# Products of f32 values with one plain f32 matmul in place of three f32r ones, in a four-layer graph network on one core

## The chip, the core and the metric

The kernel runs on one core of a Trainium2 chip. A core has a matrix engine (TensorE, called PE in the profile; its weight loads are PEld), VectorE (DVE), ScalarE (ACT), GpSimd (POOL), a queue that issues transfers (SyncE, SP), an on-chip memory (SBUF) and the banks in which matmuls leave their results (PSUM). The engines run side by side, each through its own list of instructions in order, and they meet only at semaphores. The metric is the device time of one execution in microseconds (us); lower is better.

## The reference, cut to what matters

`x` has 8 batches of 1024 nodes with 128 channels; `adj` is 1024 x 1024.

```python
h = jnp.maximum(_layernorm(x, axis=-1), 0.0)
x = x + _L0_gnn_ref(h, adj, L0_gnn_W, L0_gnn_b)
h = jnp.maximum(_layernorm(x, axis=-1), 0.0)
x = x + _L1_gnn_ref(h, adj, L1_gnn_w, L1_gnn_a_src, L1_gnn_a_dst)
h = jnp.maximum(_layernorm(x, axis=-1), 0.0)
x = x + _L2_gnn_ref(h, adj, L2_gnn_g_w, L2_gnn_g_b, L2_gnn_weight, L2_gnn_bias)
h = jnp.maximum(_layernorm(x, axis=-1), 0.0)
x = x + _L3_gnn_ref(h, adj, adj, L3_gnn_weight_1)
...
# layer 0: normalised adjacency, then a product of each row with W
out = jnp.einsum('nm,bmc->bnc', A_norm, x)
out = jnp.einsum('bnc,oc->bno', out, W) + b
...
# layer 1: graph attention
h = jnp.einsum('bnf,fo->bno', x, w)
e_src = jnp.einsum('bno,o->bn', h, a_src)
e_dst = jnp.einsum('bno,o->bn', h, a_dst)
e = jax.nn.leaky_relu(e_src[:, :, None] + e_dst[:, None, :], negative_slope=NEG_SLOPE)
alpha = jax.nn.softmax(jnp.where(mask, e, -jnp.inf), axis=-1)
out = jnp.einsum('bij,bjo->bio', alpha, h)
...
# layer 2: res = si + sj + relation * w_r + g_b; again a row product at the end
agg = jnp.einsum('bij,bjd->bid', res, inputs)
return agg @ weight + bias
```

Layer 3 applies `adj` three times to the batches and mixes the results with `weight_1`.

## The kernel before

A matmul here multiplies f32 numbers. The kernel mostly does that with f32r, a reduced form of f32: a tensor is split into a high part and a low part (`_hi`, `_lo`), and a product is three f32r matmuls, high by low, high by high and low by high. `product()` issues these three (lines 1424 to 1426). A high part is a copy by ScalarE; the low part is a subtraction by VectorE or GpSimd.

Layers 0 to 2 go through a pipeline over the 8 batches. Iteration `t` works on several batches at once: the attention of batch t-1, the projection and the scores of batch t, layer 2 of batch t-2, layer 0 of batch t+2. The order of the work on each engine is written out by hand in `iteration(t)`, with a `fill()` before it and a `drain()` for the last batches behind it; the drain also begins layer 3. After the drain come the three applications of `adj` in layer 3 (line 1583), 320 us of the span.

The steps of a batch `b` that the change and the prediction speak of:

- `l0_propagate` and `l2_propagate` multiply by the adjacency, 512 columns at a time, in f32r (lines 1402 to 1411). The result of half `h` lies in one of two PSUM banks (`side0`, `side1`; the tables `SIDE_STEPS` and `SIDE_BANK` say who takes which when).
- ScalarE copies it to `ot_hi` (`evacuate_hi`, line 609), VectorE subtracts to get `ot_lo` (`evacuate_lo`, line 969), and the bank is free only after that.
- `rows_out` (steps `L0w`, `L2w`) multiplies each of the 8 blocks of 128 rows by a 128 x 128 weight: 3 matmuls of 128 columns for each block.
- `l1_turn` (step `hT`) transposes the normalised rows; ScalarE and VectorE split them into `u_hi` and `u_lo`. `l1_project` (`h1_0`, `h1_1`, `h1_2`) multiplies the 8 blocks with `w`, to which the two attention vectors are added as columns (130 columns). `l1_rows` (`D0`, `D1`) makes the row of `e_dst`, spread over all partitions, from `u` with 3 matmuls of 512 columns for each half.
- `leaky` (line 997) and `score` (line 1006) on VectorE, and `exponential` (line 645) on ScalarE make one of 8 tiles of 128 x 1024 probabilities in `tm`; `turn_p` (line 1373) transposes it into `tr`; `pt_high` (ScalarE, line 653) and `pt_low` (VectorE, line 1014) split it into `pt_hi` and `pt_lo`.
- `attend` (line 1495) sums probabilities times `h`: for a pair of tiles 8 blocks x 3 matmuls of 256 columns. `turn_back` (`BT`) turns the sum back, `residual1` adds it.
- `split_u2` puts the normalised rows of layer 2 into the buffer `u`, which `hT` of a later batch also uses.
- `l2_spread` (line 1546) is written as two matmuls of plain f32 values, 128 columns each.

```python
def product(dst, l_hi, l_lo, r_hi, r_lo):
    nc.tensor.matmul(dst, l_hi, r_lo, start=True, stop=False)
    nc.tensor.matmul(dst, l_hi, r_hi, start=False, stop=False)
    return nc.tensor.matmul(dst, l_lo, r_hi, start=False, stop=True)
```

## Time and profile before

| | |
|---|---|
| median of 3 runs | 861.13 us (858.05 to 861.57) |
| the profiled execution, its own time | 862.26 us |
| its span | 860.4 us |
| TensorE busy | 797.1 us (93%) |
| VectorE busy | 551.5 us (64%) |
| ScalarE busy | 387.0 us (45%) |
| GpSimd busy | 225.4 us (26%) |
| mean granted clock of TensorE | 0.95 of full speed |

The span is what the profile covers; 1.9 us of the execution's own time lie around it. Busy shares are means over the whole span, which has parts of a different kind: loading and fill up to 102 us, the iterations up to 440 us, the drain up to about 540 us, layer 3 after that.

### The profile page before, as it was taken

How to read it: one execution, taken by the hardware profiler on the slowest of the kernel's cores; microseconds unless marked ns; L12 is line 12 of the kernel's file. 1: busy time of each engine (PE TensorE's matmuls, PEld its weight loads, DVE VectorE, ACT ScalarE, POOL GpSimd, SP SyncE). 2: the span in 40 equal slices, each digit the busy share in tenths (PEclk: the TensorE clock that was granted, in tenths of full speed). 3: DMA queues.
4: the chain of work that ended last, by engine and by line, in shares of the span. 5: the costliest groups of instructions: out<-in, count | busy, mean ns of one | idle time of the engine just before them, and what ended most of it. 6: DMA issues, size and time to landing. Idle time of an engine off the chain costs nothing.

```text
span 860.4 us, 13013 instructions
## 1 busy us (share of the span) xinstructions
PE 797.1 (93%) x4513; PEld 690.3 (80%) x4513; DVE 551.5 (64%) x1435; ACT 387.0 (45%) x794; POOL 225.4 (26%) x385
## 2 busy tenths in 40 slices
PE   4597888999999999999889698999999999999998
PEld 4486788988988889988888686788888888888886
DVE  4534888898998999989989986742233543222211
ACT  5433667565755675647662657521121542111100
POOL 2441223634343435353151354200101110000000
PEclk7597699999999999999989799999999999999999
DMA  7010020100111011000100121030000001000011
GB/s 264 8 50 26 1 74 1 50 26 24 49 49 31 18 49 50 27 25 26 50 1 27 45 99 50 1 108 15 1 1 12 25 26 37 1 1 0 1 50 49
DMA packets 24020, 31.09 MB, mean 36 GB/s; under 512 B 1312, under 2 KB 18720, under 8 KB 23968
## 3 DMA queue, kind: packets, MB, share of 16 engines
q1 hardware_dynamic: 23968, 30.41, 10.2%
q8 instruction: 30, 0.49, 0.2%
q14 instruction: 22, 0.18, 0.1%
HBM read 17.83 MB, written 12.58 MB: 35 GB/s over the span
## 4 chain that ended last, share of the span: by engine, by line
PE 74%; DVE 9%; issue 8%; POOL 5%; ACT 2%; DMA 1%; SPq 1%; DVEq 0%; POOLq 0%; ACTq 0%
PE tr L1583 30%; PE side L1402 7%; PE side L1409 7%; PE side L1411 7%; PE pv_bank L1495 4%; PE tr L1373 3%; DVE tm L997 2%; PE side L1424 2%; PE side L1426 2%; PE side L1425 2%; POOL g_lo L474 2%; DVE xb L1092 2%; PE tr L1424 1%; PE tr L1426 1%; PE tr L1425 1%
## 5 line engine op out<-in xcount | busy, mean ns | idle before, releaser
L1583 PE MATMUL tr<-uu_hi,at_lo 128*128 128x512 f32 x384 | 149.9, 390 | 0.0
L1583 PE MATMUL tr<-uu_lo,at_hi 128*128 128x512 f32 x384 | 149.5, 389 | 0.0
L1583 PE MATMUL tr<-uu_hi,at_hi 128*128 128x512 f32 x384 | 149.4, 389 | 0.0
L709 ACT ACTIVATE uu_hi<-v 128x512 fp32r<-128x512 f32 x32 | 20.2, 632 | 153.2 <-DVE v L1153 153.2
L1153 DVE TENSOR_TENSOR v<-tr,v 128x512 f32<-128x512 f32 x32 | 22.1, 692 | 104.2 <-PE tr L1583 104.2
L1006 DVE CUSTOM_DVE_ANT_0 tm<-mask,tm 128x1024 f32<-128x1024 bf16 x64 | 86.5, 1367 | 0.5
L1373 PE MATMUL tr<-ident,tm 128*128 128x128 f32 x512 | 72.3, 291 | 15.1 <-DVE pt_lo L1014 8.9
L645 ACT ACTIVATE tm<-tm,dm 128x1024 f32<-128x1024 f32 x64 | 73.5, 1149 | 25.0 <-DVE dm L1006 23.2
L1583 PEld LDWEIGHTS tr<-uu_lo,at_hi 128*128 128x128 f32 x384 | 72.1, 188 | 14.9
L1583 PEld LDWEIGHTS tr<-uu_hi,at_lo 128*128 128x128 f32 x384 | 72.1, 188 | 14.9
L1583 PEld LDWEIGHTS tr<-uu_hi,at_hi 128*128 128x128 f32 x384 | 72.1, 188 | 14.9
L997 DVE SCALAR_TENSOR_TENSOR tm<-d_row,s_col 128x1024 f32<-128x1024 f32 x64 | 81.5, 1293 | 2.5 <-PE tr L1373 2.0
L653 ACT ACTIVATE pt_hi<-tr 128x1024 fp32r<-128x1024 f32 x64 | 64.5, 1023 | 29.8 <-PE tr L1373 29.6
L1014 DVE TENSOR_TENSOR pt_lo<-tr,pt_hi 128x1024 fp32r<-128x1024 f32 x64 | 76.1, 1208 | 2.2 <-ACT pt_hi L653 2.1
L1495 PE MATMUL pv_bank<-pt_lo,h_hi 128*128 128x256 f32 x256 | 75.1, 293 | 0.0
L1373 PEld LDWEIGHTS tr<-ident,tm 128*128 128x128 f32 x512 | 61.3, 150 | 16.7 <-issue 9.7
L1495 PE MATMUL pv_bank<-pt_hi,h_hi 128*128 128x256 f32 x256 | 73.0, 285 | 0.0
L1495 PE MATMUL pv_bank<-pt_hi,h_lo 128*128 128x256 f32 x256 | 72.9, 285 | 0.0
L294 POOL TENSOR_TENSOR lt<-st 128x8 f32<-128x8 f32 x32 | 8.0, 250 | 220.1 <-issue 113.1
L1402 PE MATMUL side<-at_lo,g_hi 128*128 128x512 f32 x128 | 54.0, 422 | 12.3 <-POOL g_lo L474 12.3
L1409 PE MATMUL side<-at_hi,g_hi 128*128 128x512 f32 x128 | 55.3, 432 | 0.0
L1402 PE MATMUL side<-at_lo,u 128*128 128x512 f32 x128 | 52.1, 407 | 0.8 <-POOL u L494 0.6
(173 smaller groups left out, 1872.2 us busy)
## 6 DMA issues: line engine op xcount, KB each, us to landing
a_nat<-in_adj SPq DMA_DIRECT2D x8, 512.0 KB, 8.2
x_scratch<-xa SPq DMA_DIRECT2D x8, 512.0 KB, 4.6
xb<-x_scratch SPq DMA_DIRECT2D x8, 512.0 KB, 3.3
x_scratch<-xb SPq DMA_DIRECT2D x8, 512.0 KB, 2.6
xg<-x_scratch SPq DMA_DIRECT2D x8, 512.0 KB, 5.7
out<-xg SPq DMA_DIRECT2D x16, 256.0 KB, 2.3
xc<-in_x SPq DMA_DIRECT2D x7, 512.0 KB, 3.9
tm<-in_x SPq DMA_DIRECT2D x1, 512.0 KB, 9.4
```

The costliest lines, as they stand in the source:

```text
L645: nc.scalar.activation(tm[:, i % 4, :], tm[:, i % 4, :], ACT.Exp, bias=dm[:, i:i + 1], scale=-1.0, accum_out=rsum[:, i:i + 1]).then_inc(ex ...
L653: nc.scalar.activation(pt_hi[:, p % 2, :, a * P:(a + 1) * P], tr[a][:, :].rearrange("p (k i) -> p k i", i=P), ACT.Copy).then_inc(p_hi, 1)
L997: nc.vector.scalar_tensor_tensor(out=tm[:, i % 4, :], in0=d_row[:, :], scalar=s_col[:, i:i + 1], in1=d2_row[:, :], op0=ALU.add, op1=ALU.ma ...
L1006: nc.vector.tensor_tensor_reduce(tm[:, i % 4, :], mask[:, i, :], tm[:, i % 4, :], -1.0, 3.4e38, ALU.add, ALU.min, dm[:, i:i + 1]).then_inc ...
L1014: nc.vector.tensor_tensor(pt_lo[:, p % 2, :, cols], tr[a][:, :].rearrange("p (k i) -> p k i", i=P), pt_hi[:, p % 2, :, cols].bitcast(f32), ...
L1373: return nc.tensor.transpose(dst, src, ident[:, :])
L1402: nc.tensor.matmul(bank[:, :], hi(j), at_lo[:, j, cols], start=(j == 0), stop=False, skip_group_check=True)
L1409: nc.tensor.matmul(bank[:, :], hi(j), at_hi[:, j, cols], start=False, stop=False, skip_group_check=True)
L1411: last = nc.tensor.matmul(bank[:, :], lo(j), at_hi[:, j, cols], start=False, stop=(j == T - 1), skip_group_check=True)
L1424: nc.tensor.matmul(dst, l_hi, r_lo, start=True, stop=False)
L1495: last = nc.tensor.matmul(dst, w[:, block_], m[:, p % 2, j, :], start=(j == 0 and w is h1_hi and m is pt_lo), stop=(j == T - 1 and w is h1 ...
L1583: last = nc.tensor.matmul(ring[n % 4][:, :], w[:, j, i * P:(i + 1) * P], m[:, j, :], start=(j == 0 and w is at_lo), stop=(j == T - 1 and m ...
```

## The change

Five things are changed.

1. `rows_out` and `l1_project` use one plain f32 matmul for each block, from unsplit tensors (`ot0`, `ot2`, `h1t`, and weights `w0t`, `w2r`, `w1a`). So ScalarE's copy alone empties the bank (`evacuate`), and `evacuate_lo` is gone.
2. `l1_rows` no longer multiplies: for each half it transposes four blocks, made of the column of `e_dst` in `h1s` spread to 128 columns. It therefore waits for `h1s`.
3. The turned rows of layer 1 have a buffer of their own (`h1t`), so `u` belongs to layer 2 alone, and layers 0 and 2 have `ot0` and `ot2` apart.
4. For the last batch (`split(b)` is false for b = 7) the probabilities are not split: ScalarE writes `pt_full`, VectorE has no `pt_low`, `split_h1` and `h1_low` fall away, and `attend` is 8 plain f32 matmuls of 256 columns for each pair.
5. The orders of `fill`, `iteration` and `drain` on every engine, and the tables of the two banks, are written anew; the rolled loop covers one iteration less.

```diff
             @for_batches
-            def evacuate_hi(b, step, h, dst, done):
-                if step == "hT" and exists(b - 3):
-
-                    wait(act, *filled("L2p1", b - 3))
-                    wait(act, moments_done, b - 2)
+            def evacuate(b, step, h, dst):
                 k, n = side(f"{step}{h}", b)
                 act.wait_ge(side_full[k], n + 1)
                 nc.scalar.activation(dst[:, h * HALF:(h + 1) * HALF], side_bank[k][:, :],
-                                     ACT.Copy).then_inc(done, 1)
+                                     ACT.Copy).then_inc(side_free[k], 1)
...
-                nc.scalar.activation(pt_hi[:, p % 2, :, a * P:(a + 1) * P],
+                dst, done = (pt_hi, p_hi) if split(b) else (pt_full, p_out[a])
+                nc.scalar.activation(dst[:, p % 2, :, a * P:(a + 1) * P],
...
-            @for_batches
-            def evacuate_lo(b, step, h, hi, lo, hi_done):
-
-                k, n = side(f"{step}{h}", b)
-                dve.wait_ge(hi_done, 2 * b + h + 1)
-                cols = slice(h * HALF, (h + 1) * HALF)
-                nc.vector.tensor_tensor(lo[:, cols], side_bank[k][:, :], hi[:, cols].bitcast(f32),
-                                        ALU.subtract).then_inc(side_free[k], 1)
...
-            def rows_out(b, step, prop, h, r_hi, r_lo):
+            def rows_out(b, step, prop, h, ot, w):
 
                 wait(pe, *drained(f"{prop}{h}", b))
                 bank, full = take(f"{step}{h}", b)
                 for q in range(HT):
-                    block_ = slice((h * HT + q) * P, (h * HT + q + 1) * P)
-                    last = product(bank[:, q * P:(q + 1) * P], ot_hi[:, block_], ot_lo[:, block_], r_hi[:, :], r_lo[:, :])
+                    last = nc.tensor.matmul(bank[:, q * P:(q + 1) * P], ot[:, (h * HT + q) * P:(h * HT + q + 1) * P],
+                                            w[:, :], start=True, stop=True)
...
             def l1_rows(b, h):
 
-                wait(pe, *drained(f"hT{h}", b))
-                cols = slice(h * HALF, (h + 1) * HALF)
+                wait(pe, *drained(f"h1_{h + 1}", b))
                 bank, full = take(f"D{h}", b)
-                product(bank[:, :], w1_hi[:, C + 1:C + 2].broadcast_to([P, P]),
-                        w1_lo[:, C + 1:C + 2].broadcast_to([P, P]),
-                        u_hi[:, cols], u_lo[:, cols]).then_inc(full, 1)
+                for q in range(HT):
+                    i = h * HT + q
+                    last = turn(bank[:, q * P:(q + 1) * P], h1s[:, i, C + 1:C + 2].broadcast_to([P, P]))
+                last.then_inc(full, 1)
...
+                    if not split(b):
+                        last = nc.tensor.matmul(dst, h1s[:, j, 0:C], pt_full[:, p % 2, j, :],
+                                                start=(j == 0), stop=(j == T - 1))
+                        continue
...
             def iteration(t):
                 turn_p(t - 1, 2)
-                rows_out(t + 1, "L0w", "L0p", 1, w0t_hi, w0t_lo)
                 l1_project(t, 0)
+                l1_project(t, 1)
                 turn_p(t - 1, 3)
-                l1_project(t, 1)
+                rows_out(t + 1, "L0w", "L0p", 1, ot0, w0t)
+                attend(t - 1, 0)
                 l1_rows(t, 0)
-                attend(t - 1, 0)
-                l1_rows(t, 1)
                 l1_project(t, 2)
                 turn_p(t - 1, 4)
                 turn_p(t - 1, 5)
+                l1_rows(t, 1)
                 attend(t - 1, 1)
```

How the order moves is seen in the lists of instructions themselves. First TensorE in the rolled iteration, before, around the second part of the projection, `D0` and the first `attend` (`u` is the split pair of turned rows, `side` a bank):

```order
L1426 MATMUL side<-w_hi,u 128x130
L114 REGISTER_ALU [waits side_free0]
L1424 MATMUL side<-u,w_hi 128x512 [waits side_free1]
L1425 MATMUL side<-u,w_hi 128x512
L1426 MATMUL side<-u,w_lo 128x512
L114 REGISTER_ALU [waits h1_lo_done,p_lo]
L1495 MATMUL pv_bank<-pt_lo,h_hi 128x256 [waits av_read]
```

TensorE at the same place in the changed kernel, from the last `turn_p` ahead of the first `attend` on (`w0t,ot` is `L0w1` of batch t+1; `w1a,h1t` the projection):

```order
L1330 MATMUL tr<-ident,tm 128x128 [waits p_out1,exps]
L1330 MATMUL tr<-ident,tm 128x128 x7
L119 REGISTER_ALU
L119 REGISTER_ALU [waits side_free1]
L1402 MATMUL side<-w0t,ot 128x128 [waits side_free1]
L1402 MATMUL side<-w0t,ot 128x128 x3
L119 REGISTER_ALU [waits h1_lo_done,p_out1,p_out0]
L1461 MATMUL pv_bank<-pt_lo,h_hi 128x256 [waits av_read]
```

```order
L119 REGISTER_ALU [waits side_free0]
L1330 MATMUL side<-ident,h1s 128x128 [waits side_free1]
L1330 MATMUL side<-ident,h1s 128x128 x3
L1420 MATMUL side<-w1a,h1t 128x130 [waits side_free0,side_free1]
L1420 MATMUL side<-w1a,h1t 128x130
```

`L0w1` has moved behind both `turn_p` and is 4 matmuls in place of 12; `D0` has moved behind the first `attend` and is 4 transposes of blocks from `h1s`; the last two blocks of the projection follow it as 2 matmuls in place of 6.

Second, TensorE in the drain where the last batch is attended, in the changed kernel. Before, each such `attend` was 24 rows of `pt_lo` and `pt_hi` with 256 columns:

```order
L1330 MATMUL tr<-ident,tm 128x128 [waits p_out0,exps]
L1330 MATMUL tr<-ident,tm 128x128 x7
L1457 MATMUL pv_bank<-pt_full,h1s 128x256 [waits side_free0,av_read,p_out1,p_out0]
L1457 MATMUL pv_bank<-pt_full,h1s 128x256 x7
L1330 MATMUL tr<-ident,tm 128x128 [waits p_out1,exps]
```

The first `attend` of the last batch now stands ahead of its fourth `turn_p`; before it stood behind the fifth.

Third, VectorE in the drain, between two `pt_low` of batch 6, before:

```order
L1014 TENSOR_TENSOR pt_lo<-tr,pt_hi 128x8x128 [waits p_hi] x2
L997 SCALAR_TENSOR_TENSOR tm<-d_row,s_col 128x1024 [waits p_tr]
L1092 SCALAR_TENSOR_TENSOR xb<-hw_row,sji,xb 128x128 [waits sji_step,xb_biased]
L1092 SCALAR_TENSOR_TENSOR xb<-hw_row,sji,xb 128x128 x7
L969 TENSOR_TENSOR ot_lo<-side,ot_hi 128x512 [waits o2_hi]
L1103 TENSOR_TENSOR xb<-side,xb 128x512 [waits hw_added,side_full1]
```

and in the changed kernel:

```order
L994 TENSOR_TENSOR pt_lo<-tr,pt_hi 128x8x128 [waits p_hi]
L1072 SCALAR_TENSOR_TENSOR xb<-hw_row,sji,xb 128x128 [waits sji_step,xb_biased]
L1072 SCALAR_TENSOR_TENSOR xb<-hw_row,sji,xb 128x128 x7
L1083 TENSOR_TENSOR xb<-side,xb 128x512 [waits hw_added,side_full1]
L1083 TENSOR_TENSOR xb<-side,xb 128x512 [waits hw_added,side_full0]
L977 SCALAR_TENSOR_TENSOR tm<-d_row,s_col 128x1024 [waits p_tr] x2
```

The subtraction of line 969 is gone from between the two additions to `xb`, and the scores of the last batch follow at once.

## Rows read from the trace of the kernel before

**Rows 1.** The page: the span, and the share of each engine.

```profile
span 860.4 us, 13013 instructions
...
PE 797.1 (93%) x4513; PEld 690.3 (80%) x4513; DVE 551.5 (64%) x1435; ACT 387.0 (45%) x794; POOL 225.4 (26%) x385
```

**Rows 2.** Busy time of the engines by stretch; the columns are named first.

```profile
core 0: us, PE busy (x) PEld busy (x) DVE busy (x) ACT busy (x) POOL busy (x), PEclk, DMA share, GB/s
...
34.00:102.00 68.00, 56.89 (x264) 48.17 (x265) 33.48 (x81) 27.77 (x59) 25.91 (x47) 0.77 0.07 24
102.00:158.50 56.50, 51.26 (x348) 46.42 (x347) 45.24 (x92) 33.76 (x59) 20.19 (x32) 0.97 0.08 29
...
214.80:271.10 56.30, 55.41 (x382) 49.77 (x381) 53.26 (x139) 35.14 (x66) 23.77 (x37) 1.00 0.11 38
...
384.40:440.00 55.60, 50.85 (x348) 46.96 (x347) 53.07 (x135) 34.84 (x62) 20.27 (x29) 0.91 0.08 29
440.00:480.00 40.00, 36.10 (x246) 32.86 (x245) 34.55 (x85) 21.20 (x36) 7.42 (x5) 0.95 0.11 39
480.00:539.50 59.50, 48.27 (x296) 42.06 (x297) 48.71 (x168) 37.16 (x91) 30.42 (x65) 0.91 0.15 54
```

**Rows 3.** Waits in one iteration, 214.8 to 271.1: total, times, longest.

```profile
DVE xb L1040 <- PE side L1373: 1.8, 1, 1.8
...
DVE ot_lo L969 <- ACT ot_hi L609: 1.4, 3, 0.5
...
PE side L1402 <- POOL g_lo L474: 0.9, 1, 0.9
```

**Rows 4.** Timeline of TensorE, 215 to 232: start, duration, engine, line, operation.

```profile
217.14 0.28 PE L1424 MATMUL side<-w_lo,u 128*128 128x130 f32 x1
...
217.47 0.28 PE L1424 MATMUL side<-w_lo,u 128*128 128x130 f32 x1
...
223.23 0.40 PE L1424 MATMUL side<-u,w_hi 128*128 128x512 f32 x1
...
223.93 0.22 PE L1424 MATMUL side<-w_lo,u 128*128 128x130 f32 x1
```

**Rows 5.** Chain that ended last, 440 to 540: start, length, what, count.

```profile
458.44 0.45 PE misc L1546 x4
...
467.75 4.41 PE pv_bank L1495 x24
472.16 0.87 PE tr L1373 x8
...
474.34 2.83 PE pv_bank L1495 x24
```

**Rows 6.** Line 1546: instruction, count, shortest, median and longest ns.

```profile
L1546 PE MATMUL misc<-w,small x32: 271/275/275, 182.2 to 550.1; 128*128 128x128 f32 x32
```

**Rows 7.** Groups by line: count, busy us, mean ns, idle before them.

```profile
L1014 DVE TENSOR_TENSOR pt_lo<-tr,pt_hi 128x1024 fp32r<-128x1024 f32 x64 | 76.1, 1208 | 2.2 <-ACT pt_hi L653 2.1
...
L969 DVE TENSOR_TENSOR ot_lo<-side,ot_hi 128x512 fp32r<-128x512 f32 x32 | 22.0, 688 | 33.5 <-ACT ot_hi L609 33.4
...
L969 DVE TENSOR_TENSOR u<-side,u 128x512 fp32r<-128x512 f32 x16 | 10.9, 684 | 0.8 <-ACT u L609 0.8
```

**Rows 8.** Timeline of VectorE in the same iteration.

```profile
239.85 2.30 DVE L1014 TENSOR_TENSOR pt_lo<-tr,pt_hi 128x1024 fp32r<-128x1024 f32 x2
242.58 0.69 DVE L969 TENSOR_TENSOR ot_lo<-side,ot_hi 128x512 fp32r<-128x512 f32 x1 [0.42 <-ACT ot_hi L609]
243.19 2.18 DVE L1092 SCALAR_TENSOR_TENSOR xb<-hw_row,sji,xb 128x128 f32<-128x128 f32 x8
```

**Rows 9.** Waits of TensorE, 384 to 545.

```profile
PE tr L1373 <- DVE pt_lo L1014: 4.5, 2, 4.1
PE side L1373 <- ACT avt L662: 2.8, 2, 2.6
PE side L1373 <- DVE u L969: 2.7, 1, 2.7
```

441 lines of the change are left out of this document (207 added, 234 removed).

## The prediction

> **What bounds the kernel now.** I read the page first. TensorE is busy for 93% of the span and VectorE for 64% [rows 1], but that is a mean over parts of different kinds, so the busy time by stretch comes next [rows 2]. The rows to look at are the iterations. One iteration of the steady part takes 56.30 us; TensorE is busy for 55.41 of them and VectorE for 53.26. Both are nearly full. The waits of that iteration say which of them leads: TensorE waits 0.9 us, for a low part made by GpSimd; VectorE waits 1.8 us for a turned block of TensorE and 1.4 us for copies of ScalarE before its own subtractions [rows 3]. So TensorE sets the pace and VectorE follows 3 us behind it. Work taken from TensorE alone would stop paying after about 3 us, when VectorE became the bound; the change takes from both.
>
> Outside the steady part TensorE has holes. The iteration of batch 6 (384.4 to 440.0) has 4.75 us without TensorE, and the two stretches of the drain 3.9 and 11.2 us, 15.1 together [rows 2]. The waits put them down to VectorE's `pt_low` (4.5 us), its subtraction for `u` (2.7 us), and ScalarE's copy `avt` (2.8 us) [rows 9]. The granted clock falls there to 0.91, and a piece of `attend` that takes 2.83 us at full clock takes 4.41 us in the drain [rows 5]: the half-rate level, 1.2 in place of 2.4 GHz, behind holes in TensorE's work.
>
> **Products, 192 of them (24 for each batch).** Three f32r matmuls of 130 columns start 0.33 us before the next three, 217.14 to 217.47 [rows 4]. What one plain f32 product costs the trace shows in `l2_spread`: 8 batches x 2 products are 32 records, so one product is two records [rows 6], and the 4 records of one call take 0.45 us, 0.225 for each product [rows 5]. The saving is 0.105 us each. The nearest doubt is that `l2_spread` has one column spread out as its stationary side, while the new products have a real block; but the transposes have a real f32 block there too and 8 of them take 0.87 us, 0.109 each [rows 5], the same as a record. I take 0.225. A full block could cost more; that is the rival on the slow side.
>
> A rule speaks against this part. The Trainium skill (FP8 and Floating Point Precision, TensorE Precision Notes) says that a true f32 product is four passes through the array. Four passes against three is a loss: as an estimate from that page, with 0.11 us for each pass, it would be 0.44 against 0.33. The row of `l2_spread` gives half of that, 0.225, because an f32r matmul of 128 columns here is no faster than 0.11 us while 256 columns take 0.118 (24 in 2.83 us). By the row the 192 products save 20 us, by the rule they cost 21.
>
> **The rows of `e_dst`.** Before, one half is three matmuls of 512 columns, 0.70 us (223.23 to 223.93) [rows 4]; now four transposes at 0.109, 0.44. That is 0.26 each, 0.53 for a batch. They now wait for ScalarE's copies of `h1s`. The order puts the first `attend` (2.83 us) between the projection and `D0`, and two `turn_p` (1.7 us) ahead of `D1`, which covers ScalarE's copies; so I cost the new wait at nothing. Uncovered it would be a copy, about 0.5 us, twice in an iteration.
>
> **VectorE.** Gone are all `evacuate_lo`: 32 for `ot_lo` and 16 for `u`, 0.68 us each by their mean [rows 7]. In place one takes 0.61 us, since the next starts at 243.19 behind 242.58 [rows 8]: 3.7 us in an iteration, and with them the 1.4 us of waits for ScalarE. VectorE's need falls to 53.26 - 3.7 = 49.6 us, TensorE's to 55.41 - 24 x 0.105 - 0.53 = 52.4. TensorE stays the bound. For batch 7 8 `pt_low` fall away, 1.15 us each (2.30 for two) [rows 8]: 9.2 us in the drain. GpSimd loses one `h1_low`, ScalarE one `split_h1`; neither bounds a stretch, so I count nothing.
>
> **The last `attend`.** It goes from 24 f32r matmuls, 2.83 us, to 8 plain ones of 256 columns. No row has a plain f32 matmul of more than 128 columns. The low bound is that columns cost nothing: 8 x 0.225 = 1.8 us, a gain of 1.0 for each pair. The high bound is cost by columns: 8 x 0.45 = 3.6 us, a loss of 0.8. A record of 512 f32r columns costs twice one of 256 (0.23 against 0.118), so I take cost by columns: 4 x 0.8 = 3.1 us more. The low end would be 7.2 us better.
>
> **The orders.** I followed one new iteration through with these durations. TensorE has no place where it must stand for long: `BT0` now stands ahead of the first part of `L0p` and gives `residual1` 6 us before its bank is wanted; `split_g` comes 5 us ahead of `L0p`, enough for GpSimd's `g_lo` of some 3 us; `u` no longer ties layer 2 of one batch to the projection of a later one. The tightest place is `residual0`, which must empty a bank for `h1_1` some 1.6 us after the last `L0w0`. So I leave 0.4 of the 0.9 us of waits in an iteration, and give 0.5 back.
>
> **The sum,** on the profiled execution:
> - Iterations 2 to 5: each 3.05 + 0.5, together 14.2 us. Iteration 1 has no layer 2 yet, 16 products: 1.7 + 0.5 + 0.5 = 2.7. Together 16.9.
> - Fill and iteration 0 (34 to 102): 28 products and one pair of rows, 3.5 us at full clock; the granted clock there is 0.77 [rows 2], so 4.5.
> - Iteration 6: 20 products and the rows, 2.6 us, and half of its 4.75 us of holes, 2.4: 5.0.
> - The drain: 24 products and the rows, -3.1; `attend` +3.1; half of the 15.1 us of holes, 7.5, since VectorE is rid of 9.2 + 2.4 us there; one slow `attend` at full clock again, 4.41 - 2.83 = 1.6. Together 9.1.
> - Layer 3: 8 products of batch 7 lie in its start, where TensorE is full: 0.8.
>
> 36.3 us. The profiled execution took 862.3 us, so 826; the median of before, 861.1, is 1.1 us lower, so 825.
>
> Half of the holes is my choice. The ends are none of them and all of them.
>
> **Rivals.**
> 1. TensorE's own work is all that is gained; the new orders bring as many waits as they take. Then the gain is 192 x 0.105 + 8 x 0.53 + 1 for the slow clock in the fill - 3.1 = 22.4 us: 839 us. For it: the orders are tight, VectorE's need is 49.6 of 52.4 us, and the new `D` steps and the plain copies lengthen some chains. Against it: two of the named waits in the drain hang on VectorE's subtractions, which are gone.
> 2. All holes after 384 go (9.9 us more than I count), and `attend` costs 1.8 us: 825 - 9.9 - 7.2 = 808 us. For it: VectorE's relief in the drain is as large as its holes. Against it: the holes also come from chains over four engines that the change leaves (`norm_stats`, GpSimd, ScalarE, `split_u2`).
> 3. Slower: one mechanism, a record of a plain product with a full block costs 0.22 us, not 0.11. Then 192 products lose 0.11 us each, 21 us in place of 20 saved: 825 + 41 = 866 us. It decides at 0.44 us for a product; above some 0.42 the kernel is no faster. It is what the rule of the four passes gives. Against it are the rows of `l2_spread` and of the transposes.
> 4. No change: the scores wait in each iteration for `D1` behind the new chain. VectorE's 49.6 us of need leave it 6.7 us in an iteration of 56.3, so the wait would have to be that long each time.
>
> **How the numbers follow.** My case, between 816 and 833, 60%; the first rival, 833 to 846, 25%; the second, under 816, 9%; the third 3%; the fourth 3%. The range from 814 to 842 leaves out most of the second rival, the upper part of the first, and the last two. A change under 0.5% (4.3 us) can't be told from none here. Faster by more 94%, within it 3%, slower 3%.
>
> **What the changed profile would show.** An iteration of 52.5 to 53 us with TensorE busy for all but 0.5. Two records for each product, 0.22 to 0.23 us together. VectorE's busy share in an iteration near 49.6 us. In the drain fewer holes, and a plain `attend` of 3.6 us. I would be wrong if a product took over 0.3 us, if TensorE waited over 1 us in an iteration (for `residual0` or `h1s` first), or if the drain kept its 15 us of holes.

## The result, and the profile after

The changed kernel takes 848.75 us (median of 4 runs, 848.27 to 850.94) against 860.16 for the kernel before (4 runs, 858.05 to 861.57) in the same session. The ratio is 0.9874, 95% interval 0.9845 to 0.9904: faster by 1.3%. I had predicted 825.0 with a range of 814 to 842. The sign was right and the size was a third of what I forecast.

The page after, to be read beside [rows 1]:

```profile
span 846.5 us, 12425 instructions
...
PE 774.5 (92%) x4305; PEld 666.8 (79%) x4305; DVE 521.9 (62%) x1374; ACT 388.7 (46%) x793; POOL 256.3 (30%) x384
```

TensorE lost 22.6 us of busy time, and my sum gives 23.9 for work and clock. The span fell by 13.9 only; 8.7 us came back as time in which TensorE stands still. That the two totals of busy time lie close is luck: stretch by stretch (below) they differ, 10.1 us for 6.7 in the start and 1.8 more for 4.2 less in the drain.

To see where, I cut both traces at the same event, the first matmul of layer 2's moments (`misc<-u,sv`) of batch 0, 4 and 7. What is called the drain from here on is the stretch from batch 4's mark to batch 7's; it begins inside iteration 6. Busy time between these marks, before (an iteration is the second line):

```profile
core 0: us, PE busy (x) PEld busy (x) DVE busy (x) ACT busy (x) POOL busy (x), PEclk, DMA share, GB/s
0.00:175.49 175.49, 139.19 (x807) 122.79 (x808) 115.09 (x277) 94.60 (x175) 61.81 (x114) 0.83 0.16 58
231.87:288.50 56.63, 55.73 (x381) 49.88 (x380) 53.59 (x143) 35.13 (x66) 24.18 (x37) 1.00 0.11 37
401.63:545.29 143.66, 123.79 (x773) 110.14 (x772) 124.10 (x350) 82.08 (x168) 50.20 (x81) 0.90 0.11 41
545.29:860.40 315.11, 311.70 (x1415) 258.12 (x1413) 98.84 (x255) 69.76 (x187) 15.99 (x42) 1.00 0.07 22
```

And after:

```profile
0.00:171.16 171.16, 129.11 (x758) 114.08 (x758) 108.55 (x252) 95.28 (x175) 69.36 (x113) 0.94 0.17 59
224.99:278.76 53.77, 52.74 (x360) 47.23 (x359) 50.88 (x133) 35.62 (x66) 30.36 (x38) 1.00 0.11 39
385.72:533.76 148.04, 125.60 (x721) 107.79 (x720) 114.42 (x354) 82.89 (x175) 50.20 (x82) 0.91 0.11 40
533.76:846.50 312.74, 309.12 (x1397) 255.97 (x1395) 95.86 (x245) 68.07 (x179) 15.93 (x42) 1.00 0.07 22
```

| stretch | before | after | difference | of it TensorE busy | of it TensorE idle |
|---|---|---|---|---|---|
| start, to batch 0's moments | 175.49 | 171.16 | -4.3 | -10.1 | +5.8 |
| four iterations, batch 0 to 4 | 226.14 | 214.56 | -11.6 | -11.7 | +0.1 |
| one of them | 56.63 | 53.77 | -2.9 | -3.0 | +0.1 |
| drain, batch 4 to 7 | 143.66 | 148.04 | **+4.4** | +1.8 | +2.6 |
| the rest, mostly layer 3 | 315.11 | 312.74 | -2.4 | -2.6 | +0.2 |

The drain is the surprise: I had it 9 us shorter, with 5 more from the iteration ahead of it, and it is 4.4 us longer. Of the 22.3 us between the forecast for the profiled execution (826) and its 848.3, 18.5 lie here. TensorE's waits there after (total, times, longest):

```profile
PE tr L1382 <- DVE ht_lo L1113: 5.0, 3, 3.0
PE tr L1330 <- ACT tm L652: 3.7, 1, 3.7
PE tr L1330 <- DVE pt_lo L994: 3.6, 3, 1.8
PE side L1330 <- ACT avt L670: 3.3, 2, 2.4
```

and before, from batch 4's to batch 7's moments:

```profile
PE tr L1373 <- DVE pt_lo L1014: 4.5, 2, 4.1
PE side L1373 <- ACT avt L662: 2.8, 2, 2.6
PE side L1373 <- DVE u L969: 2.7, 1, 2.7
PE tr L1424 <- DVE xg L1143: 2.2, 1, 2.2
PE tr L1424 <- DVE ht_lo L1133: 2.2, 2, 1.7
```

The wait for `u` is gone, as it should be, and others took its place. VectorE has 9.7 us less to do there (124.10 to 114.42), and TensorE waits more.

The single operations cost what I said. In the changed kernel one product is two records (128 records for 64 products with `w0t`), four products take 0.89 us, from 235.66 to the start of the transposes behind them, and the plain `attend` is 16 records in 3.46 us (the last row):

```profile
L1402 PE MATMUL side<-w0t,ot x128: 270/275/348, 50.8 to 374.1; 128*128 128x128 f32 x128
```

```profile
235.66 1.05 PE L1402 MATMUL side<-w2r,ot 128*128 128x128 f32 x8
236.55 1.04 PE L1330 MATMUL tr<-ident,tm 128*128 128x128 f32 x8
```

```profile
487.85 3.46 PE pv_bank L1457 x16
```

### The profile page after: what moved, and what is told of

Its sections match the earlier page's. It is cut to its first block and busy times, and to the rows that moved or that the text cites. A ratio compares the mean times of both kernels' runs of the same rounds, so it can differ in the third digit from the quotient of the medians.

```text
span 846.5 us, 12425 instructions
## 1 busy us (share of the span) xinstructions
PE 774.5 (92%) x4305; PEld 666.8 (79%) x4305; DVE 521.9 (62%) x1374; ACT 388.7 (46%) x793; POOL 256.3 (30%) x384
## 5 line engine op out<-in xcount | busy, mean ns | idle before, releaser
L977 DVE SCALAR_TENSOR_TENSOR tm<-d_row,s_col 128x1024 f32<-128x1024 f32 x64 | 95.3, 1508 | 2.8 <-ACT d_row L643 1.7
L986 DVE CUSTOM_DVE_ANT_0 tm<-mask,tm 128x1024 f32<-128x1024 bf16 x64 | 92.1, 1448 | 0.9
L1330 PE MATMUL tr<-ident,tm 128*128 128x128 f32 x512 | 69.8, 285 | 15.6 <-DVE pt_lo L994 9.7
L1549 PEld LDWEIGHTS tr<-uu_hi,at_lo 128*128 128x128 f32 x384 | 72.1, 188 | 15.1 <-issue 0.3
L298 POOL TENSOR_TENSOR lt<-st 128x8 f32<-128x8 f32 x32 | 18.5, 577 | 198.0 <-issue 110.5
L994 DVE TENSOR_TENSOR pt_lo<-tr,pt_hi 128x1024 fp32r<-128x1024 f32 x56 | 67.1, 1214 | 2.6 <-ACT pt_hi L661 2.6
L661 ACT ACTIVATE pt_hi<-tr 128x1024 fp32r<-128x1024 f32 x56 | 56.7, 1027 | 25.4 <-PE tr L1330 25.4
L1461 PE MATMUL pv_bank<-pt_lo,h_hi 128*128 128x256 f32 x224 | 66.4, 296 | 0.0
L1360 PE MATMUL side<-at_lo,g_hi 128*128 128x512 f32 x128 | 53.8, 420 | 11.0 <-POOL g_lo L478 10.8
L1461 PE MATMUL pv_bank<-pt_hi,h_lo 128*128 128x256 f32 x224 | 63.8, 285 | 0.0
L1461 PE MATMUL pv_bank<-pt_hi,h_hi 128*128 128x256 f32 x224 | 63.8, 285 | 0.0
```

Of the source, the lines that this page charges most:

```text
L661: nc.scalar.activation(dst[:, p % 2, :, a * P:(a + 1) * P], tr[a][:, :].rearrange("p (k i) -> p k i", i=P), ACT.Copy).then_inc(done, 1)
L977: nc.vector.scalar_tensor_tensor(out=tm[:, i % 4, :], in0=d_row[:, :], scalar=s_col[:, i:i + 1], in1=d2_row[:, :], op0=ALU.add, op1=ALU.ma ...
L986: nc.vector.tensor_tensor_reduce(tm[:, i % 4, :], mask[:, i, :], tm[:, i % 4, :], -1.0, 3.4e38, ALU.add, ALU.min, dm[:, i:i + 1]).then_inc ...
L994: nc.vector.tensor_tensor(pt_lo[:, p % 2, :, cols], tr[a][:, :].rearrange("p (k i) -> p k i", i=P), pt_hi[:, p % 2, :, cols].bitcast(f32), ...
L1330: return nc.tensor.transpose(dst, src, ident[:, :])
L1360: nc.tensor.matmul(bank[:, :], hi(j), at_lo[:, j, cols], start=(j == 0), stop=False, skip_group_check=True)
```

## The experiments

Fifteen kernels ran, each with 4 to 12 executions beside the kernel before. All numbers of a trace below are cut at the same marks: iteration is the mean of the four, drain is batch 4 to 7, busy, idle and VectorE busy are of the drain, busy and idle TensorE's. A trace is a single execution. Most lie within some 1 us of their kernel's median, but x8's took 2.5 us less, x11's 2.4 and x15's 3.2 us more. The columns of a trace are therefore good to a microsecond or two, not to the tenths that they show.

| kernel | us | ratio, 95% interval | iteration | drain | busy | idle | VectorE busy |
|---|---|---|---|---|---|---|---|
| before | 860.2 | | 56.5 | 143.7 | 123.8 | 19.9 | 124.1 |
| changed | 848.75 | 0.9874 [0.9845, 0.9904] | 53.6 | 148.0 | 125.6 | 22.4 | 114.4 |
| x1 | 869.13 | 1.0106 [1.0082, 1.0130] | 58.9 | 145.3 | 120.7 | 24.6 | 116.4 |
| x2 | 873.50 | 1.0144 [1.0118, 1.0170] | 59.3 | 147.3 | 119.7 | 27.6 | 107.2 |
| x3 | 854.66 | 0.9948 [0.9927, 0.9968] | 53.6 | 155.7 | | | |
| x4 | 856.46 | 0.9961 [0.9948, 0.9975] | 53.6 | 150.5 | | | |
| x5 | 847.36 | 0.9850 [0.9822, 0.9878] | 53.6 | 147.8 | | | |
| x6 | 853.39 | 0.9907 [0.9874, 0.9940] | 53.6 | 153.3 | | | |
| x7 | 847.41 | 0.9853 [0.9826, 0.9880] | 55.4 | 140.3 | 116.6 | 23.7 | 119.7 |
| x8 | 856.38 | 0.9948 [0.9930, 0.9967] | 53.6 | 155.1 | 123.1 | 32.0 | 122.7 |
| x9 | 858.27 | 0.9975 [0.9958, 0.9991] | 57.6 | 139.6 | 115.7 | 23.9 | 119.6 |
| x10 | 850.13 | 0.9901 [0.9878, 0.9924] | 55.3 | 143.7 | 120.7 | 23.0 | 111.1 |
| x11 | 850.88 | 0.9885 [0.9859, 0.9912] | 53.6 | 152.1 | | | |
| x12 | 853.23 | 0.9913 [0.9888, 0.9937] | 53.7 | 151.2 | 122.6 | 28.7 | 123.6 |
| x13 | 853.89 | 0.9921 [0.9897, 0.9945] | 53.6 | 152.7 | 123.3 | 29.3 | 114.4 |
| x14 | 851.40 | 0.9894 [0.9879, 0.9909] | 55.9 | 140.7 | | | |
| x15 | 843.97 | 0.9806 [0.9793, 0.9820] | 55.2 | 139.6 | 115.8 | 23.8 | 119.6 |

### The operations without the new orders: x1 and x2

x1 is the changed kernel with the order of the kernel before on all engines and in the tables of the banks, except that `h1_2` stands ahead of `D1`, on whose copies `D1` now waits; the last batch is split.

```diff
-    return not known(b) or b < B - 1
+    return True
...
-LOOP_FROM, LOOP_TO = 2, B - 4
+LOOP_FROM, LOOP_TO = 2, B - 3
```

> The kernel before with the plain row products, the rows of e_dst from h1s and the separate buffers, but with the orders and bank tables of before (only D1 and h1_2 change places, as D1 needs h1_2) and with the last batch's probabilities split as before. If the operations are worth what the sum gave them (192 products at 0.105 us, 8 pairs of rows at 0.53 us, some waits), it is 20 to 27 us faster than before, 833 to 840 us, which would be faster than the changed kernel: the new orders then lose time. If the new orders are needed to get anything from the operations, it is within 8 us of before, with new waits of TensorE in each iteration.

869.13 us. The plain products alone made the kernel slower, though TensorE's busy time on the page is 774 us, as in the changed kernel. The waits of TensorE from 150 to 400 us say why:

```profile
PE side L1339 <- ACT h1s L623: 15.0, 6, 3.0
PE side L1369 <- POOL g_lo L478: 4.8, 4, 1.3
PE side L1339 <- DVE xa L965: 3.2, 4, 0.9
```

The transposes that make `D` (L1339, reading `h1s`) wait for ScalarE's copies, 3 us at a time. In the changed kernel that wait isn't there between 176 and 400 us. So this dependence, which I costed at nothing, costs nothing only in the order that was made for it.

x2 is x1 with the last `attend` unsplit:

```diff
-                pt_low(B - 1, 0)
...
-                split_h1(B - 1)
```

> As the run before, and the last batch attended from unsplit f32 probabilities, still with the old orders. TensorE needs 4 x 0.65 us more for attend (16 records took 3.46 us in the changed kernel against 2.83), VectorE 9.2 us less. If VectorE's pt_low held the drain up, it is 3 to 7 us faster than the run with the split; if the chain behind the last attend held it up, it is equal or up to 3 us slower.

873.5 us, 4.4 us more than x1, 2 of them in the drain (the two ratios' intervals overlap, 1.0118 against 1.0130, so the step is likely, not certain). VectorE has 9.2 us less to do there, and TensorE's idle time is 27.6 us against 24.6.

### Moving steps in the drain: x3, x4, x5, x6, x11

The changed kernel's last interval in the drain (batch 6's moments to batch 7's) is 50.1 us, against 44.4 before. These five kernels move a few steps there.

x3 takes batch 7's `residual1` and what follows it ahead of other work on each engine:

```diff
                 split_h3(0, 0)
+                residual1(B - 1, 0)
+                residual1(B - 1, 1)
+                norm_stats(B - 1, 2)
                 norm_stats3(2)
```

> The changed kernel with the last batch's layer 2 chain moved forward in the drain: both BT turns at once behind the last attend, residual1 and the statistics ahead of read_v of layer 3 on VectorE, its coefficients ahead of the third batch's of layer 3 on GpSimd, its normalisation ahead of apply_norm3(2) on ScalarE, split_u2 ahead of two reads. If the order of the drain lost the time, the stretch from the moments of batch 6 to those of batch 7 (50.1 us in the changed kernel, 44.4 before) shrinks to 43 to 46 us and the kernel takes 842 to 845 us, 4 to 7 less than the changed one. If TensorE's half clock and layer 3's own chain set that stretch, it stays at 848 to 850 us.

854.66, slower than the changed kernel. VectorE reached the residual before the state of batch 7 had been loaded, and everything behind it waited. VectorE's line:

```profile
509.01 2.16 DVE L1020 SCALAR_TENSOR_TENSOR xb<-side,rinv,xb 128x128 f32<-128x128 f32 x8 [3.54 <-DMA xb<-x_scratch]
```

TensorE's wait for `ht_lo` went from 5.0 to 10.6 us. x4 is x3 with batch 7's layer 2 also ahead of steps of layer 3:

```diff
+                l2_propagate(B - 1, 0, 0)
                 multiply_w3(1, 4)
                 multiply_w3(1, 5)
+                l2_moments(B - 1)
                 turn_h3(2, 0)
```

> The run before, with layer 2 of the last batch also moved forward on TensorE (ahead of the last products of the second batch of layer 3) and its node scores on VectorE. If holes are left that TensorE could fill with it, 1 to 3 us less than the run before; if TensorE is full there by then, equal to it; if u comes too late for it, up to 3 us more.

856.46. The last interval is 52.5 and the rest 5 us longer: work was only moved over the mark.

The load gave a new theory: batch 6's layer-2 product, its residual, store and load of the state, and batch 7's layer 2 are one chain of latencies. x5 starts that chain earlier.

```diff
-                attend(B - 1, 3)
                 rows_out(B - 2, "L2w", "L2p", 1, ot2, w2r)
+                attend(B - 1, 3)
...
-                apply_norm3(0)
                 evacuate(B - 2, "L2p", 1, ot2)
+                apply_norm3(0)
```

> The changed kernel, with two steps exchanged on TensorE (the product of batch 6's layer 2, second half, ahead of the last group of batch 7's attention) and two on ScalarE (the eviction of batch 6's propagation, second half, ahead of the first normalisation of layer 3). All else stays. In the changed kernel the last interval between the first moments of two batches in the drain is 50.1 us, against 44.4 before. Theory A, the drain is set by a chain of latencies from batch 6's layer-2 product over residual, store and load of the state (2.6 and 3.4 us) to batch 7's layer 2: the product starts some 3.5 us earlier, so the last interval falls to 46 to 47.5 and the time to 845 (843.5 to 847). Theory B, TensorE's own work at its granted clock sets the drain (it is busy 42.6 of the 50.1 us): the exchange moves only the holes, 847.5 to 850.

The transfer moved as meant: the load of the state is issued at 504.84 us, in the changed kernel at 507.59.

```profile
504.84 0.33 SPq L384 DMA_DIRECT2D xb<-x_scratch  x1
```

But the residual that uses it starts at 515.27, against 512.99, since it stands in VectorE's queue behind layer 3's first reads, and these come 1 to 2 us later with `attend` now in front of them:

```profile
515.27 0.86 DVE L1020 SCALAR_TENSOR_TENSOR xb<-side,rinv,xb 128x128 f32<-128x128 f32 x3
```

The interval is 49.8, the time 847.36, not to be told from 848.75. The theory of the load as the chain's head is not borne out: the load came 2.75 us earlier and the residual behind it 2.3 us later.

x6 adds to x5 the order of before for the steps of batch 7 between its last attention and its layer 2.

```diff
-                coefficients3(2)
                 coefficients(B - 1, 2)
+                coefficients3(2)
...
-                turn_h3(0, 0)
-                multiply_w3(0, 0)
                 turn_back(B - 1, 1)
+                turn_h3(0, 0)
+                turn_h3(0, 1)
+                multiply_w3(0, 0)
```

> The kernel with the two exchanges of x5, and besides the steps of batch 7 between its last attention and its layer 2 in the order of the kernel before: both halves of turning its attention back ahead of layer 3's first product, VectorE's first residual and statistics of batch 7 ahead of the third batch's statistics of layer 3, GpSimd's coefficients of batch 7 ahead of those of layer 3's third batch, ScalarE's normalisation of batch 7 ahead of two copies. Theory A (chain of latencies with the store and the load in it): the last interval of the drain comes to that of the kernel before, 44 to 46 us, and the time to 842 (838 to 845.5). Theory B (TensorE's own work): 847 to 850. An earlier attempt on VectorE's order alone was 6 us slower, since the residual stood at the head of its queue before its load had landed; if that recurs, VectorE waits over 2 us for the load of the state and the time is 850 or more.

853.39, and the last interval 55.3 us: both theories wrong, slower by 6 us than x5. TensorE now waits 5.7 us for VectorE's reads of layer 3 (`xg`), which stand behind the residual. x11 adds to x5 one move of ScalarE alone:

```diff
                 copy_v(1, 0)
+                apply_norm(B - 1, 2)
                 copy_v(1, 1)
                 copy_v(1, 2)
                 copy_v(1, 3)
-                apply_norm(B - 1, 2)
```

> x5 (the changed kernel with batch 6's layer-2 product ahead of batch 7's last group of attention) and besides ScalarE's layer-2 normalisation of batch 7 ahead of three groups of copies of layer 3 behind which it stood: in the changed kernel its coefficients were ready at 520.5 us and it began at 522.96. Theory A, that normalisation is on the chain to batch 7's layer 2 and moments: the last interval in the drain falls by the wait, 2 to 2.5 us, from 49.8 to about 47.5, and the time from x5's to 844.5 to 846. Theory B, the copies that it displaces by 3.2 us stop TensorE's layer 3 products as long: 847 to 849.

850.88 (846.32 to 853.26), the interval 54.1 us, and a new wait of 3.7 us for `xg`; the trace is of its slowest execution, and its ratio can't be told from x5's. No move in this place gained. My reading is that two chains share the engines, batch 7's layer 2 and the start of layer 3, and what is put ahead of one is taken from the other.

### The dependence of D on its own: x7

x7 is the kernel before in its own orders, with plain products, the last batch split, and `D` from the transposed `h` by one plain matmul for each half:

```diff
-                wait(pe, *drained(f"h1_{h + 1}", b))
+                wait(pe, *drained(f"hT{h}", b))
...
+                nc.tensor.matmul(bank[:, :], w1a[:, C + 1:C + 2].broadcast_to([P, P]), h1t[:, cols],
+                                 start=True, stop=True).then_inc(full, 1)
```

> The kernel before with its own orders throughout and the last batch's attention split; every layer's row product by one plain f32 matmul each, and the rows of layer 1's second score formed by one plain matmul of 256 columns from the transposed h as in the kernel before (there by three). So these rows no longer wait for ScalarE's staging of h1, as they do in the changed kernel and in x1 (15 us of TensorE's waits from 150 to 400 us name that staging there, at 58.9 us an iteration). Theory A, this new dependence is what made the plain products slower in the old orders: an iteration of 53.5 to 54.5 us, and the time 840 to 850. Theory B, the plain products' other side effects (buffers that come free later, GpSimd and VectorE in each other's way) made it: 58 to 59 us an iteration, 864 to 870.

847.41 us: 21.7 less than x1, and the same as the changed kernel without any new order. Beside the form of `D`, x7 differs from x1 only in what hangs on it: `D1` stands ahead of `h1_2` again, with its copy and its waits. The iteration is 55.4, 1 us over theory A, the drain 140.3 us. Busy time of x7 in an iteration, the drain and the rest:

```profile
224.26:279.76 55.50, 53.41 (x355) 47.26 (x354) 50.50 (x135) 35.24 (x66) 24.78 (x37) 1.00 0.11 38
390.44:530.76 140.32, 116.60 (x739) 101.33 (x738) 119.65 (x342) 82.08 (x168) 49.49 (x81) 0.94 0.11 42
530.76:845.30 314.54, 310.96 (x1407) 257.29 (x1405) 97.82 (x254) 69.74 (x187) 15.93 (x42) 1.00 0.07 22
```

An iteration has 2.1 us of idle TensorE in place of 1.0 and 0.7 us more of work (a `D` matmul is 2 records of 512 columns). In the drain TensorE has 7.2 us less work than before and 3.9 us more idle time.

### Does VectorE's relief remove holes? x8 and x10

x8 is the changed kernel with the last batch split again: VectorE gets its 8 `pt_low` back, `attend` is 2.83 us again.

```diff
-    return not known(b) or b < B - 1
+    return True
...
                 score(B - 1, 4)
+                pt_low(B - 1, 0)
                 leaky(B - 1, 5)
```

> The changed kernel in its own orders, but with the last batch's attention summed from split probabilities as in the other batches: VectorE again forms eight low parts (1.15 us each, 9.2 us), ScalarE one rounding and GpSimd one low part of h1, and a group of the attention takes 2.83 us in place of 3.46. Theory A, the drain is a chain of latencies in which TensorE's longer attention counts and VectorE's relief does not (in the old orders the plain attention cost 4.3 us): 845 to 848, 1 to 3 us faster than the changed kernel. Theory B, as I predicted, the relief of VectorE takes away holes of TensorE: 852 to 856, the drain 3 to 7 us longer.

856.38, 7.6 us slower; theory B. TensorE's idle time in the drain is 32.0 us against 22.4, and `pt_lo` is named for 11.8. I put the eight steps where they seemed to fit, and `invert_sums` one place forward, so this prices them at my places. x10 makes the same edit in the other direction where the order wasn't mine, on x7:

> x7 with one edit: the last batch's attention summed from f32 probabilities that are not split. It takes from VectorE 8 steps of 1.15 us, from ScalarE and GpSimd one step each, and makes each of four groups 0.63 us longer. Theory A, the relief of VectorE removes holes of TensorE in the drain (x8 is 7.7 us slower than the changed kernel, which has the plain form): 839 to 844. Theory B, it costs what TensorE's own work grows by, 2.5 us, and a little more for waits behind it, as the pair x1 and x2 showed (4.3 us): 849 to 853.

```diff
-                pt_low(B - 1, 0)
...
-                pt_low(B - 1, 7)
```

850.13, 2.7 us above x7, at the edge of what the intervals can tell apart; theory B this time. The drain:

```profile
389.09:532.82 143.73, 120.72 (x707) 103.97 (x706) 111.10 (x334) 80.98 (x167) 48.88 (x80) 0.93 0.11 41
```

Against x7, VectorE has 8.5 us less to do, TensorE's idle time falls by 0.7, its work rises by 4.1. And its waits in the drain now name GpSimd's low part of `u` and ScalarE's `avt`:

```profile
PE side L1361 <- POOL u L500: 10.0, 2, 6.6
PE side L1331 <- ACT avt L668: 5.3, 2, 3.5
```

In x7 they were 4.6 and 4.4, with 4.7 for `pt_lo`, which is now 0.2. The hole changed its name and stayed.

### The drain's order or what the loop leaves? x12 and x13

x12 is the changed kernel up to the end of iteration 6, and behind it all steps in x7's order; x13 is x12 with the last batch unsplit, so it has all edits of the change and differs from the changed kernel in the drain's order alone. Their first lines on TensorE:

```diff
                 turn_p(B - 2, 2)
                 l1_project(B - 1, 0)
-                l1_project(B - 1, 1)
                 turn_p(B - 2, 3)
+                l1_project(B - 1, 1)
+                l1_rows(B - 1, 0)
                 attend(B - 2, 0)
```

> The changed kernel with its own orders in the fill and the seven iterations, and from there on the order in which x7 (and so the kernel before) has the same steps on TensorE, VectorE, ScalarE and GpSimd; the last batch's attention is split again. x7 needs 140.3 us from the first moments of batch 4 to those of batch 7, the changed kernel 148.0, and its four iterations take 214.5 against 221.5 in x7. Theory A, the changed kernel lost the gain in its drain by the order made anew there: the drain comes to 140 to 143 us and the time to 839 to 843. Theory B, the drain is paid for by the loop's order, which leaves it other work or a lower clock: 846 to 852.

> x12 with the last batch's attention summed from f32 probabilities that are not split: all four edits of the change, only the order of the drain differs from the changed kernel. If the unsplit form costs by itself what x10 shows against x7 (2.7 us), 842 to 846; if it pays where the loop is fast, as x8 against the changed kernel suggests (7.7 us), 834 to 838. Against the changed kernel (848.75) this run alone prices the order of the drain.

853.23 and 853.89 us. Theory A (839 to 843 us) fails: the order that takes 140.3 us behind the old loop takes 151.2 behind the new one.

```profile
385.52:536.74 151.22, 122.56 (x743) 108.25 (x742) 123.58 (x354) 82.24 (x168) 49.76 (x83) 0.86 0.11 39
```

It is 4.9 us of idle time and 6.0 of TensorE's busy time more, at a granted clock of 0.86 against 0.94. Between x12 and x13 VectorE has 9.2 us less to do, and the drain is no shorter. Against the changed kernel x13 is 5.1 us slower (4.0 by the two ratios), so the order made anew in the drain was the better one behind the new loop; it isn't what lost the time.

### The iteration: x9, x14, x15

x9 is x7 with two moves on VectorE, to take away TensorE's two named waits.

```diff
+                split_g(t + 2)
                 leaky(t, 2)
                 leaky(t, 3)
-                split_g(t + 2)
...
                 residual0(t + 2, 0)
+                residual0(t + 2, 1)
                 leaky(t, 6)
                 score(t, 6)
-                residual0(t + 2, 1)
```

> x7 (old orders, plain row products, the rows of the second score by one plain product from the transposed h, last batch split) with two moves on VectorE in each iteration: the split of layer 0's normalised state two steps earlier, the second half of layer 0's residual two steps earlier. In x7 TensorE's only named waits from 176 to 400 us are for layer 0's low part (4.8 us in four, 1.3 the longest) and for that residual (2.5 in three), 1.9 us in an iteration of 55.4. Theory A, these two waits are what the old orders still cost: the iteration falls to 53.7 to 54.5 and the time to 841 to 844. Theory B, VectorE (busy 49 of 54 us) only hands the delay on to the steps that now stand behind: 846 to 849.

858.27. The iteration is 57.6, 2.2 us longer than in x7; the waits aimed at shrank (the longest for `g_lo` 0.8 in place of 1.3), and new ones for `h1t` (1.2), `u`, `xb` and `pt_lo` came. x14 makes one step of the first move, x15 one step of the second:

```diff
                 leaky(t, 2)
+                split_g(t + 2)
                 leaky(t, 3)
-                split_g(t + 2)
```

> x7 with the split of layer 0's normalised state (VectorE) one step earlier in each iteration, and nothing else. x9 moved it two steps and the second half of layer 0's residual two steps: iterations 57.7 us against 55.4, although VectorE's and TensorE's work is the same. Theory A, VectorE took the split before its input was ready there (it waited 1.8 us for ScalarE's normalisation in x9) and the steps behind it came late: one step earlier, past one leaky step of 1.2 to 1.4 us, costs less and takes 1 us from TensorE's wait: 54.5 to 55.4 us an iteration, 843 to 847.5. Theory B, any step put ahead of the softmax steps delays them: 56 to 57.7, 850 to 857.

```diff
                 leaky(t, 6)
-                score(t, 6)
                 residual0(t + 2, 1)
+                score(t, 6)
                 leaky(t, 7)
```

> x7 with the second half of layer 0's residual (VectorE) one step earlier in each iteration, and nothing else. Theory A, TensorE's wait of 0.8 us for it goes: 54.6 to 55.2 us an iteration, 844 to 847. Theory B, the residual stands at the head of VectorE's queue before TensorE's product is there, holds the softmax step behind it, and that step's transposes come late: 56 to 57 us an iteration, 850 to 855.

x14: 851.40, 4.0 us above x7 with intervals that just touch (0.9879 against 0.9880), and the iteration is 55.9 us, 0.5 longer. x15: 843.97, the best of all, ratio 0.9806 against 0.9874 for the changed kernel and 0.9853 for x7, and its interval meets neither of theirs. The wait that x15 was made for is gone from its trace:

```profile
PE side L1370 <- POOL g_lo L478: 4.8, 4, 1.3
PE side L1370 <- POOL u L500: 2.3, 4, 0.7
```

but its iteration is only 0.2 us shorter than x7's (55.2). Its profiled run took 847.17 us, as long as x7's (847.13), its other four 843.7 to 844.5, so the trace does not show where that gain is.

## Why the prediction was wrong

**Products: right.** I took 0.225 us for a product, two records. Two records of 0.111 us it is, and an iteration has 2.99 us less of TensorE's work (55.73 to 52.74); I had 3.05. So the third rival, slower by a costlier record of a full block, was wrong. The Trainium skill (FP8 and Floating Point Precision, TensorE Precision Notes) gives four passes for a true f32 product. With what I took for a pass, 0.11 us at 128 columns, the rule fails; at more columns it nearly fits: a plain matmul of 256 columns takes 0.432 us (3.46 for eight), an f32r one 0.118 [rows 5], a ratio of 3.7. No trace shows the passes themselves. What was wrong was my 0.11 us for one: an f32r matmul of 128 columns costs nearly what one of 256 does.

**The last `attend`: right.** Predicted 3.6 us by columns, measured 3.46, so 2.5 us more for the four pairs, not 3.1.

**The waits of the iteration: wrong by 0.6 us each.** I gave 0.5 of 0.9 us back. TensorE is idle for 1.03 of 53.77 us. One part is where I looked, `residual0`, 0.4 us (the wait for `xa`); 0.6 is for ScalarE's copy of the moments, of which I had not thought:

```profile
PE misc L1330 <- ACT moments L677: 0.6, 1, 0.6
PE side L1420 <- DVE xa L962: 0.4, 1, 0.4
```

Four iterations gave 11.6 us, predicted 14.2. VectorE's busy time is 50.88, not 49.6: the low parts went, but `leaky` takes 1.54 us on the mean in place of 1.28 and `score` 1.53 in place of 1.42, while GpSimd is busy for 30.4 us of the iteration, not 24.2. The means hide single long steps. GpSimd's `g_lo` runs beside three `leaky`:

```profile
244.45 3.35 POOL L478 TENSOR_TENSOR g_lo<-hn,g_hi 128x1024 fp32r<-128x1024 f32 x1 [7.87 <-DVE g_hi L950]
244.29 5.79 DVE L977 SCALAR_TENSOR_TENSOR tm<-d_row,s_col 128x1024 f32<-128x1024 f32 x3
```

```profile
L977 DVE SCALAR_TENSOR_TENSOR tm<-d_row,s_col x3: 1271/1279/3402, 244.3 to 248.8; 128x1024 f32<-128x1024 f32 x3
```

Two of them take 1.27 and 1.28 us; the one that starts after `g_lo` has begun takes 3.40. Two of the iteration's eight `score`, also beside passes of GpSimd, take 2.77 and 2.07. In the kernel before it is a `score` that stands beside `g_lo` and takes 2.79 us in place of 1.22, and no `leaky` is long.

x9 compared with x7 moves the place: with `split_g` earlier the long step is a `leaky` (3.38) where x7 has a `score` (3.37), and x9's other steps of both kinds are at 1.2 to 1.3. So a pass of VectorE of about 1.3 us can become one of 3.4 us beside GpSimd's, and which step it hits follows from the order. Overlap alone is not enough, since the `leaky` ahead of the long one also runs beside `g_lo`; what decides it no run here shows. My 49.6 us had the means of the old order in it.

**`D` at nothing: right here, and only here.** The rule that I used (what lies ahead of `D` covers the copies) holds in the new order. In the old one the same dependence cost 3.6 us an iteration (58.9 against 55.4) and made the whole change a loss (x1; x7 takes it away and gains 21.7 us).

**The fill, iterations 0 and 1: 4.3 in place of 7.2.** TensorE's busy time fell more than I said, by 10.1 us, and its idle time rose by 5.8 and ate that. The granted clock rose from 0.83 to 0.94, but the clock doesn't explain the 10.1: x5 has the same fill, a clock of 0.88 there, and TensorE is busy for 127.2 us, less than the changed kernel's 129.1. How this stretch splits into busy and idle time differs between executions of the same orders; its length (171.2 us, 171.7 in x5) hardly does. In the changed kernel it waits there 10.8 us for `g_lo` (8.8 before) and 7.1 for ScalarE's normalised rows `xa` (none named before). I had counted only work in this stretch, and no wait.

**Half of the holes: the step that failed.** It was "half of the 15.1 us of holes, 7.5, since VectorE is rid of 9.2 + 2.4 us there", and the same with 2.4 us in iteration 6. VectorE did get rid of 9.7 us between the marks, and TensorE's idle time rose from 19.9 to 22.4. I had counted on 9.9 us less of it, so this term alone is 12.4 of the 18.5 us. Four pairs of kernels differ in the last batch's form:

| pair | VectorE busy in the drain | TensorE idle | time |
|---|---|---|---|
| x1 to x2 | -9.2 | +3.0 | +4.4 |
| x7 to x10 | -8.5 | -0.7 | +2.7 |
| x12 to x13 | -9.2 | +0.7 | +0.7 |
| x8 to changed | -8.3 | -9.5 | -7.6 |

In the three pairs whose order of the eight steps came from the kernel before, the relief took no holes away to speak of, and the time did not fall. In the fourth it did, from a drain in which I had placed the eight steps, one of the two longest of all. A wait that names `pt_lo` says who came last, not that VectorE's load is the cause. The changed kernel's chain that ended last shows what one such hole is made of (start, length, what):

```profile
448.84 15.78 issue
464.62 1.08 POOL lt L298
...
469.06 1.66 POOL rstd L311
470.99 3.99 issue
475.02 3.33 POOL u L500
478.39 0.79 PE side L1360
```

It goes through GpSimd's coefficients of batch 6 and its low part of `u` to TensorE's layer 2, with 4 us between, and 15.8 ahead of it, for which the chain names nobody; so the chain is shown only in part. I had written this down as an argument against rival 2 ("chains over four engines that the change leaves") and still gave half of the holes away.

**The slow clock: not given back.** I counted 1.6 us for one `attend` at full clock again. The granted clock over the drain is 0.91 against 0.90. Three slices of 3.5 us of the changed kernel show a fall behind a hole:

```profile
406.00:409.50 3.50, 2.66 (x24) 2.42 (x22) 3.50 (x8) 1.53 (x3) 0.00 (x0) 1.00 0.01 4
409.50:413.00 3.50, 0.66 (x4) 0.42 (x4) 3.50 (x9) 3.50 (x7) 0.00 (x0) 0.89 0.00 0
413.00:416.50 3.50, 2.99 (x14) 2.97 (x14) 3.50 (x5) 1.23 (x4) 2.20 (x1) 0.50 0.00 0
```

TensorE is busy for 0.66 us in the second slice and works on in the third at half clock, 1.2 in place of 2.4 GHz; it is back at full clock only after 423.5. Such a hole is paid for twice. From the granted clock, x7 is at half clock for an estimated 17 of its 140 us of drain and x12 for 42 of its 151, and x7 has 6 us less of busy time although its `D` matmuls are the dearer ones. But the sum of the holes does not set the clock: the kernel before has 19.9 us of idle time at 0.90, x7 23.7 at 0.94.

TensorE's busy time in the drain is 6.0 us above my sum (+1.8 for -4.2). The clock is some 1.6 of that, and 1.9 are steps of layer 3 that moved ahead of the mark (next paragraph). The rest is not taken apart.

**Layer 3: 2.4 in place of 0.8.** The kernels with the new order in the drain have 312.7 us there, those with the old one 314.5 to 314.7 (x7, x12, x15): the new order moved some 10 records ahead of the mark, so 1.9 us of this belong to the drain's account.

Among the rivals, the first (839 us: only TensorE's own work, the orders bring as many waits as they take) was nearest in kind, but even it was 10 us too good: over the whole span TensorE's new waits outweighed the old by 8.7 us.

The step that failed is thus the overlap: I took holes that name VectorE last for holes that VectorE's load makes. The runs show that with 8 to 9 us less load the idle time stays within 1 us or rises, as long as the order around it stays.

**What stays open.** Why the same drain takes 11 us more behind the new loop (x12 against x7) is shown as 4.9 us of idle time and 6.0 of work at a lower clock, not explained step by step. So the gain that the new loop brings (1.7 us an iteration against x7, 7 us) is lost in the drain, and no kernel that I ran keeps both. Which chain makes the new holes in the changed kernel's drain is shown for one of them only. Where x15's gain over x7 lies isn't shown either.

## What to carry to other kernels

Price the operations from rows, and price the holes from a chain: before a hole is counted as gained, follow it over all its engines and ask which step of that chain gets shorter, since a freed engine that is only named last need not give anything back. A new dependence has no price of its own; it has one in each order, so run the operations in the old order as well, and try the form without the dependence (x7 came to the same time with no new order at all). Cut traces at one event of the program, and keep work and idle time apart, or work that only moved looks like a gain.

## What the runs showed of the hardware that I had not expected

- Plain f32 against f32r depends on the columns: 0.222 to 0.111 us at 128 (a factor of 2, so one plain beats three f32r by 0.11 us), 0.432 to 0.118 at 256 (3.7, so three f32r beat one plain by 0.08). Here the plain form pays where a matmul is 128 or 130 columns wide and costs where it is 256.
- A hole of TensorE can keep costing after it ends: 0.66 us busy in a slice of 3.5, then over 10 us at half clock (above). Each drain that I sliced this way (before, changed, x7 to x10, x12, x15) has two to five stretches at half clock, and some holes have none behind them: TensorE also waits 2.2 us in x7 from 523.7, and the clock stays full.
- The same pass has no one price. `leaky` on VectorE took 1.27 us or, beside GpSimd's `g_lo`, 3.40 us in one iteration of the changed kernel (above), and GpSimd's subtraction for `u` 2.37 to 3.32 us within that kernel, for tiles of one size.
- A step of VectorE, moved past a single other one of 1.3 to 1.5 us in a queue that is 90% full, moved the whole kernel by 0.4 to 0.5% (x14 slower than x7 by 4.0 us, x15 faster by 3.4; the second is clear of the intervals, the first at their edge), with no difference in the work.
